# Two of eight basis products stored beside the rows, and gathered with them

## The chip, the cores and the metric

One core of a Trainium2 chip runs the whole program. The metric is the device time of one execution in microseconds; the kernel before took 3762.98 us, the median of three runs (3758.79 to 3763.75).

## The reference

Four graph layers follow each other over N = 50,000 nodes of 128 features and 50,000 edges sorted by destination; each adds its result to x and normalises the sum. The third and fourth are the ones touched here:

```python
x = _layernorm(x + _L2_gnn_ref(x, edge_index), axis=-1)
x = _layernorm(x + _L3_gnn_ref(x, edge_index, ...), axis=-1)

# _L2: agg = segment_sum(x[src] * norm); h = 0.9 * agg + 0.1 * x; x + relu(h)
# _L3:
w_rel = (comp @ weight.reshape(B, D_NODE * D_OUT)).reshape(R, D_NODE, D_OUT)
srcs_dense = jnp.einsum('nd,rdo->rno', vfts, w_rel)
srcs = alphas[rels] * srcs_dense[rels, src]
vrps = vrps.at[dst].add(srcs)
vrps = vrps.at[dst].add(dsts[dst])        # dsts = vfts @ update
```

With B = 8 basis matrices of 128 x 128 and R = 16 relations, the message of an edge is the sum over the bases b of coef[edge, b] * (x[src] @ weight[b]), where coef is alpha times a row of `comp`.

## The kernel before

The nodes, and the edges in their sorted order, are cut into 98 groups of G = 4 tiles of 128 rows. The program runs six stages one after the other, with a barrier between: set-up, the first layer (names `gin_`), two stages of the second (`gcn_`), the propagation of the third (`appnp_`, the function `propagate` with a number as `keep`), the messages (`msg_`), and a collecting stage (`col_`). `propagate` is used twice: for the second half of layer two (`bias_form`) and for layer three. Tables of rows between the stages lie in HBM; `x3_t` holds the result of layer three, 128 floats a row.

Every stage is a software pipeline written out by hand. Each engine runs its own loop (`sweep`, L48) over steps s, and in a step does the part with lag k for group s - k. The first ten steps are peeled, the rest runs as a loop unrolled by eight. Engines meet through semaphores; an engine's instructions run in the order in which its `step` function writes them, so that order is the order of its queue.

In the propagation POOL gathers four tiles of 128 source rows per group (`idx_gather`, L394) into a ring of eight slots. PE adds them up by destination (`window_sums`, L425): for each tile two products with 0/1 matrices (three where `win_off` says so) and one with the identity for the node's own row. ACT scales the node's row (L1166) and the sums (L1175), takes the root (L1180), normalises into `yo` (L1157) and issues the store (L1150). DVE mixes, takes the statistics, and compares indices to make the 0/1 matrices (L473).

In the messages (L1256) POOL gathers the source rows of four edge tiles into `xs` (four slots). PE turns them (L1377), ACT copies the turned rows to `xsT` (L1427). A one-hot row of the relation, turned and multiplied by a small table, gives eight coefficients per edge (`coef`). Then, for each tile, PE multiplies the turned rows by all eight bases in two products of 512 columns (L1402) into `rel[t % 2]`, two buffers of PSUM. DVE takes bases 0 to 3: two scalings (L1498) and two fused multiply-adds (L1502) into `even` and `odd`. ACT takes bases 4 to 7 into `parts` (L1447). POOL adds two halves of `parts` (L1350), and DVE makes the message of the group in three sums of 512 columns (L1518), one after each of three tiles of the next group. SP stores it. What holds PE back is L1399 and L1400: the buffer of tile t must be free of tile t - 2.

```python
pe.wait_ge(acc, DV * (G * q + t - 1))
pe.wait_ge(scaled, (B - DV) * (G * q + t - 1))
```

The collecting stage reads `x3_t` and the messages in order, turns the node's rows (L1603), and sums the messages by destination.

## Time and profile before

| what | value |
|---|---|
| median of three runs | 3762.98 us |
| profiled execution, its own time | 3756.05 us |
| its span, mean granted clock | 3754.3 us, 0.936 |
| PE, DVE, POOL, ACT busy | 83%, 69%, 69%, 65% |
| stretch of the last propagation | 1960 to 2520 us |
| stretch of the messages | 2520 to 3362 us |
| HBM traffic | 124 GB/s over the span |

The profile is of one execution. The shares are averages over all stages; the table by stretch and the timelines below them show single stages. An `x_t` in the trace is the table `x3_t` (numbers in names are left out). One float32 product of the program appears as two records of PE, one turn (a transpose) as one.

### The profile page before, as it was taken

To read this page: it belongs to the slowest core of one execution; us is meant where nothing else is said; L and a number is where in the kernel's file an instruction comes from. 1 tells how busy PE (TensorE), PEld (TensorE's weight loads), DVE (VectorE), ACT (ScalarE), POOL (GpSimd) and SP (SyncE) were. 2 spreads that over 40 slices of the span, in tenths; PEclk is the share of its full clock that TensorE was granted. 3 is DMA by queue.
4 is the path that set the end of the run, shared out by engine and by line. 5 is a ranking of instruction groups with operands and counts; after the bars stand their busy time and mean duration, and the time that the engine had idled before them with its cause. 6 is when DMAs were issued, how large, how long until landed. Compare 5 with 4: busy or idle time off the path is not lost. (4 is left out here: it accounts for less than half of the span.)

```text
span 3754.3 us, 93543 instructions
## 1 busy us (share of the span) xinstructions
PE 3102.9 (83%) x18787; PEld 2429.1 (65%) x18788; DVE 2600.6 (69%) x9547; ACT 2446.0 (65%) x7362; POOL 2579.9 (69%) x2512
## 2 busy tenths in 40 slices
PE   0999999949999994776655776749999999979997
PEld 0788888838888884666655666644444444439897
DVE  3588888843344334777765777756888888877888
ACT  0477777746666664777765777765666666645777
POOL 3766676437666636777757777758888888845665
PEclk9999999979999997888978888879999999989999
DMA  2344444334444436666644555532222222226775
GB/s 54 82 118 119 118 118 118 101 95 133 133 133 131 130 90 173 201 202 192 202 134 132 153 148 151 149 103 57 66 62 62 66 62 62 66 68 184 222 222 170
DMA packets 741313, 467.83 MB, mean 125 GB/s; under 512 B 53347, under 2 KB 709518, under 8 KB 741102
## 3 DMA queue, kind: packets, MB, share of 16 engines
q1 hardware_dynamic: 419246, 207.71, 19.5%
q0 software_dynamic: 63296, 129.40, 13.2%
q10 hardware_dynamic: 258560, 128.39, 11.7%
q8 instruction: 73, 1.20, 0.1%
q14 instruction: 138, 1.13, 0.1%
HBM read 311.03 MB, written 154.25 MB: 124 GB/s over the span
## 5 line engine op out<-in xcount | busy, mean ns | idle before, releaser
L1402 PE MATMUL msg_rel<-msg_relw,msg_xsT 128*128 128x512 f32 x1568 | 724.9, 606 | 7.4 <-DVE msg_odd L1502 1.8
L435 PE MATMUL gcn_sums<-gcn_ring,gcn_sel 128*128 x3344 | 520.1, 298 | 241.3 <-ACT gcn_v L1175 74.8
L1447 ACT ACTIVATE msg_parts<-msg_rel,msg_coef 128x128 f32<-128x128 f32 x1568 | 446.9, 368 | 298.1 <-PE msg_rel L1402 298.1
L435 PEld LDWEIGHTS gcn_sums<-gcn_ring,gcn_sel 128*128 128x128 f32 x3344 | 465.4, 208 | 262.8 <-issue 259.2
L1402 PEld LDWEIGHTS msg_rel<-msg_relw,msg_xsT 128*128 128x128 f32 x1568 | 282.4, 190 | 373.6 <-issue 235.6
L405 POOL DMA_INDIRECT gin_ring<-in_x,gin_idx x352 | 392.0, 1114 | 150.4 <-issue 113.3
L473 DVE TENSOR_TENSOR gcn_sel<-dst_win,gcn_line 128x1024 f32<-128x1024 f32 (+1 forms) x222 | 254.0, 1155 | 330.3 <-PE gcn_sums L435 330.3
L435 PE MATMUL appnp_sums<-appnp_ring,appnp_sel 128*128 x1672 | 314.8, 321 | 186.1 <-ACT appnp_v L1175 82.7
L405 POOL DMA_INDIRECT msg_xs<-x_t,msg_sidx x352 | 397.7, 1130 | 94.6 <-issue 94.5
L405 POOL DMA_INDIRECT gcn_ring<-y_t,gcn_idx x352 | 335.8, 954 | 142.5 <-issue 106.1
L405 POOL DMA_INDIRECT gcn_ring<-yz_t,gcn_idx x352 | 350.9, 997 | 101.3 <-issue 92.6
L405 POOL DMA_INDIRECT appnp_ring<-y_t,appnp_idx x352 | 350.9, 997 | 101.3 <-issue 92.6
L435 PEld LDWEIGHTS appnp_sums<-appnp_ring,appnp_sel 128*128 128x128 f32 x1672 | 269.9, 226 | 203.9 <-issue 201.7
L435 PE MATMUL gin_sums<-gin_ring,gin_sel 128*128 x1672 | 260.0, 281 | 52.5 <-DMA gin_ring<-in_x,src_idx 33.5
L435 PE MATMUL col_sums<-col_ring,col_sel 128*128 x1672 | 260.8, 282 | 26.5 <-DVE col_sel L482 12.7
L435 PEld LDWEIGHTS gin_sums<-gin_ring,gin_sel 128*128 128x128 f32 x1672 | 223.6, 194 | 58.7 <-issue 57.7
L1350 POOL TENSOR_TENSOR msg_parts<-msg_parts 128x1024 f32<-128x1024 f32 x98 | 231.7, 2365 | 29.8 <-ACT msg_parts L1447 28.3
L435 PEld LDWEIGHTS col_sums<-col_ring,col_sel 128*128 128x128 f32 x1672 | 226.0, 197 | 30.8 <-issue 30.4
L1498 DVE TENSOR_SCALAR msg_even<-msg_rel,msg_coef 128x128 f32<-128x128 f32 x392 | 134.1, 342 | 151.6 <-PE msg_rel L1402 151.6
L984 PEld LDWEIGHTS gcn_zp<-cw,gcn_hT 128*128 128x128 f32 x1568 | 190.4, 192 | 48.1 <-issue 48.1
L1175 ACT ACTIVATE appnp_v<-appnp_sums,appnp_dscale 128x128 f32<-128x128 f32 x392 | 110.8, 364 | 148.8 <-PE appnp_sums L439 140.3
L1175 ACT ACTIVATE gcn_v<-gcn_sums,gcn_dscale 128x128 f32<-128x128 f32 x392 | 111.0, 365 | 144.2 <-PE gcn_sums L439 128.6
(236 smaller groups left out, 7819.7 us busy)
## 6 DMA issues: line engine op xcount, KB each, us to landing
y_t<-gin_yo ACTq DMA_DIRECT2D x98, 256.0 KB, 2.6
gcn_yin<-y_t SPq DMA_DIRECT2D x98, 256.0 KB, 2.9
yz_t<-gcn_yo ACTq DMA_DIRECT2D x98, 256.0 KB
gcn_yin<-yz_t SPq DMA_DIRECT2D x98, 256.0 KB, 3.1
gcn_rin<-y_t SPq DMA_DIRECT2D x98, 256.0 KB, 3.9
y_t<-gcn_yo ACTq DMA_DIRECT2D x98, 256.0 KB
appnp_yin<-y_t SPq DMA_DIRECT2D x98, 256.0 KB
x_t<-appnp_yo ACTq DMA_DIRECT2D x98, 256.0 KB
```

The costliest lines, as they stand in the source:

```text
L405: nc.gpsimd.indirect_dma_start(out=tabs[0][:, m * G + t, 0:D], out_offset=None, in_=tabs[1][:, :], in_offset=bass.IndirectOffsetOnAxis(ap= ...
L435: ins = nc.tensor.matmul(sums[t], sel[:, i * G + t, :], rows[:, bass.ds(((where[t] + i) & last) * (D + 1), sums[t].shape[-1])], start=(i = ...
L473: return nc.vector.tensor_tensor(sel[:, first:first + n, :], dst_win[:, bass.ds(q * (G * WIN) + first, n)].unsqueeze(2).to_broadcast([P, n ...
L984: ins = nc.tensor.matmul(zp[:, t, :], hT[b][:, h, t * P:(t + 1) * P], cw2[:, h, :], start=(h == 0), stop=(h == H2 - 1))
L1175: nc.scalar.activation(v[b][:, t, :], sums[b][:, t, :], ACT.Copy, scale=dscale[:, bass.ds(q * G + t, 1)]).then_inc(v_ready, 1)
L1350: nc.gpsimd.tensor_tensor(half, half, parts[w][:, 2:4, :, :], ALU.add).then_inc(rested, 1)
L1402: ins = nc.tensor.matmul(rel[t % 2][:, h * B // 2:(h + 1) * B // 2, :].rearrange("p b d -> p (b d)"), xsT[:, c, t * P:(t + 1) * P], relw[: ...
L1447: nc.scalar.activation(parts[c][:, i - DV, t, :], rel[t % 2][:, i, :], ACT.Copy, scale=coef[:, c, t, i:i + 1]).then_inc(scaled, 1)
L1498: ins = nc.vector.tensor_scalar(to, rel[t % 2][:, i, :], coef[:, c, t, i:i + 1], None, ALU.mult)
```

## The change

The propagation of layer three gets three more parts per group, with lags 9 and 10 behind the sums' own: PE turns the normalised rows (TURN), ACT copies them to `xT`, PE multiplies each tile by bases 0 and 1 (PROD, 256 columns), and ACT and DVE each copy the products of two tiles into columns 128 to 383 of `yo` (TAKE). The store writes rows of 384 floats and comes at lag 11 in place of 9; `yo` has four buffers in place of two. The basis matrices `relw` are loaded in the set-up and stay.

The messages gather rows of 384 floats, with eight slots. PE multiplies by six bases, in a product of 256 columns and one of 512. DVE has four fused operations per tile: bases 2 and 3 from PSUM, added to `parts` 0 and 1, then bases 0 and 1 from the gathered row. POOL's addition is gone; the three sums of 512 columns take `even` + `odd`, `parts` 2 and `parts` 3. A gather now waits for DVE too, and PE for two of DVE's four operations on tile t - 2 in place of all.

```diff
+    MOVED = 2
+    XW = (MOVED + 1) * D
...
+    x3_t = table("x3_t", XW)
...
+                for h in range(2):
+                    weight(relw[:, h * B // 2:(h + 1) * B // 2, :],
+                           rel_w[h * B // 2:(h + 1) * B // 2].rearrange("b d o -> d b o"))
...
+          Y = 2 if bias_form else 4
...
-            LOAD, SEL, SUM, SCALE, MIX, STAT, ROOT, SHIFT, NORM, STORE = 1, 1, 2, 3, 4, 5, 6, 7, 8, 9
+            LOAD, SEL, SUM, SCALE, MIX, STAT, ROOT, SHIFT, NORM = 1, 1, 2, 3, 4, 5, 6, 7, 8
+            TURN, PROD, TAKE, STORE = (NORM, NORM, NORM, 9) if bias_form else (9, 9, 10, 11)
+            DEEP = HEAD if bias_form else HEAD + UNROLL
...
+                    if not bias_form and on(TURN):
+                        q, b = s - TURN, (m - TURN) % Y
+                        pe.wait_ge(y_ready, G * (q + 1))
+                        if on(TURN + 1):
+                            pe.wait_ge(xT_ready, q)
+                        for t in range(G):
+                            ins = nc.tensor.transpose(xTp[:, t * P:(t + 1) * P], yo[b][:, t, 0:D], ident[:])
+                        ins.then_inc(turned, 1)
...
+                    if not bias_form and on(PROD):
+                        q, b = s - PROD, (m - PROD) % 2
+                        pe.wait_ge(xT_ready, q + 1)
+                        if on(PROD + 2):
+                            pe.wait_ge(p_low, q - 1)
+                            pe.wait_ge(p_high, q - 1)
+                        for t in range(G):
+                            ins = nc.tensor.matmul(pp[b][:, t, :], xT[b][:, t * P:(t + 1) * P],
+                                                   relw[:, 0:MOVED, :].rearrange("p b d -> p (b d)"), start=True,
+                                                   stop=True)
+                        ins.then_inc(p_done, 1)
...
+                        if not bias_form:
+                            act.wait_ge(p_low, q + 1)
+                            act.wait_ge(p_high, q + 1)
                         act.dma_start(grouped(to_t, q), yo[b][:]).then_inc(y_out[b], 16)
...
+                    if not bias_form and on(TURN):
+                        q, b = s - TURN, (m - TURN) % 2
+                        act.wait_ge(turned, q + 1)
+                        if on(TURN + 2):
+                            act.wait_ge(p_done, q - 1)
+                        nc.scalar.copy(xT[b][:], xTp[:]).then_inc(xT_ready, 1)
...
+                    if not bias_form and on(TAKE):
+                        q, b, y = s - TAKE, (m - TAKE) % 2, (m - TAKE) % Y
+                        act.wait_ge(p_done, q + 1)
+                        nc.scalar.copy(yo[y][:, 0:G // 2, D:XW], pp[b][:, 0:G // 2, :]).then_inc(p_low, 1)
...
+                    if not bias_form and on(TAKE):
+                        q, b, y = s - TAKE, (m - TAKE) % 2, (m - TAKE) % Y
+                        dve.wait_ge(p_done, q + 1)
+                        nc.vector.tensor_copy(yo[y][:, G // 2:, D:XW], pp[b][:, G // 2:, :]).then_inc(p_high, 1)
...
-          SLOTS = 4
+          SLOTS = RING
...
+            low, high = slice(MOVED, B // 2), slice(B // 2, B)
...
-            HOT, TURN, COEF, REL, REST, FINAL, STORE = 1, 2, 3, 4, 5, 6, 7
-            WEIGHTS = 11
+            HOT, TURN, COEF, REL, FINAL, STORE = 1, 2, 3, 4, 5, 6
+            WEIGHTS = 9
...
+                            pool.wait_ge(acc, DV * G * (s - SLOTS + 1))
                             pool.sem_inc(turn, 1)
-                        idx_gather(pool, s, m, slot, sidx, (xs, x3_t), idx_in, src_in[slot], turn)
-                    if on(REST):
-                        q, w = s - REST, (m - REST) % 4
-                        pool.wait_ge(scaled, (B - DV) * G * (q + 1))
-                        half = parts[w][:, 0:2, :, :]
-                        nc.gpsimd.tensor_tensor(half, half, parts[w][:, 2:4, :, :], ALU.add).then_inc(rested, 1)
-                sweep(step, REST)(pool)
+                        idx_gather(pool, s, m, slot, sidx, (xs, x3_t), idx_in, src_in[slot], turn, XW)
+                sweep(step, 0)(pool)
...
-                                pe.wait_ge(acc, DV * (G * q + t - 1))
+                                pe.wait_ge(acc, DV * (G * q + t - 2) + DV - MOVED)
                                 pe.wait_ge(scaled, (B - DV) * (G * q + t - 1))
-                            for h in range(2):
+                            for part in (low, high):
                                 ins = nc.tensor.matmul(
-                                    rel[t % 2][:, h * B // 2:(h + 1) * B // 2, :].rearrange("p b d -> p (b d)"),
+                                    rel[t % 2][:, part, :].rearrange("p b d -> p (b d)"),
                                     xsT[:, c, t * P:(t + 1) * P],
-                                    relw[:, h * B // 2:(h + 1) * B // 2, :].rearrange("p b d -> p (b d)"),
-                                    start=True, stop=True)
...
+                                    relw[:, part, :].rearrange("p b d -> p (b d)"), start=True, stop=True)
...
+                                dve.wait_ge(src_in[slot], base[slot] + nth(q, slot, SLOTS, 16 * G))
                             dve.wait_ge(rel_done, G * q + t + 1)
-                            for i in range(DV):
-                                to = (even, odd)[i % 2][c][:, t, :]
-                                if i < 2:
-                                    ins = nc.vector.tensor_scalar(to, rel[t % 2][:, i, :], coef[:, c, t, i:i + 1], None,
-                                                                  ALU.mult)
-                                else:
-                                    dve.wait_ge(acc, DV * (G * q + t) + i - 1)
-                                    ins = nc.vector.scalar_tensor_tensor(
-                                        out=to, in0=rel[t % 2][:, i, :], scalar=coef[:, c, t, i:i + 1], in1=to,
-                                        op0=ALU.mult, op1=ALU.add)
+                            for n, i in enumerate((2, 3, 0, 1)):
+                                to = (even, odd)[n % 2][c][:, t, :]
+                                if n == 0:
+                                    dve.wait_ge(scaled, (B - DV) * (G * q + t) + 2)
+                                elif n >= 2:
+                                    dve.wait_ge(acc, DV * (G * q + t) + n - 1)
+                                made = rel[t % 2][:, i, :] if i >= MOVED else xs[:, slot * G + t, (i + 1) * D:(i + 2) * D]
+                                ins = nc.vector.scalar_tensor_tensor(
+                                    out=to, in0=made, scalar=coef[:, c, t, i:i + 1],
+                                    in1=parts[c][:, n, t, :] if n < 2 else to, op0=ALU.mult, op1=ALU.add)
...
-                                dve.wait_ge(rested, q + 1)
-                                terms = mo[b], parts[w][:, t - 1, :, :]
+                                dve.wait_ge(scaled, (B - DV) * G * (q + 1))
+                                terms = mo[b], parts[w][:, t + 1, :, :]
...
-                        sp.dma_start(xin[:, m, :, :], grouped(x3_t, s)).then_inc(x_in[m], 16)
+                        sp.dma_start(xin[:, m, :, :], grouped(x3_t, s)[:, :, 0:D]).then_inc(x_in[m], 16)
```

How the rows of three queues change, in steps of the peeled part. **ACT in the last propagation**, one step of the loop (`appnp_v` are the scaled sums, `rs` the root, `pp` the products, `xTp` the turned rows). Before:

```order
L1150 DMA x_t<-appnp_yo 128x4x128
L1157 ACTIVATE appnp_yo<-appnp_u,appnp_nm,appnp_rd 128x128 x4
L1166 ACTIVATE appnp_xr<-appnp_yin,appnp_rscale 128x128 x4
L1175 ACTIVATE appnp_v<-appnp_sums,appnp_dscale 128x128 x4
L1180 ACTIVATE appnp_rs<-appnp_rv 128x4
```

Now:

```order
L1188 DMA x_t<-appnp_yo 128x4x384
L1195 ACTIVATE appnp_yo<-appnp_u,appnp_nm,appnp_rd 128x128 x4
L1202 COPY appnp_xT<-appnp_xTp 128x512
L1210 ACTIVATE appnp_xr<-appnp_yin,appnp_rscale 128x128 x4
L1219 ACTIVATE appnp_v<-appnp_sums,appnp_dscale 128x128 x4
L1224 ACTIVATE appnp_rs<-appnp_rv 128x4
L1228 COPY appnp_yo<-appnp_pp 128x2x256
```

The copy of the turned rows stands between norm and residual, and the copy of the products last in the step, directly ahead of the next step's store.

**DVE in the messages**, the four small operations of one tile and the sum that follows them. Before:

```order
L1498 TENSOR_SCALAR msg_even<-msg_rel,msg_coef 128x128
L1498 TENSOR_SCALAR msg_odd<-msg_rel,msg_coef 128x128
L1502 SCALAR_TENSOR_TENSOR msg_even<-msg_rel,msg_coef,msg_even 128x128
L1502 SCALAR_TENSOR_TENSOR msg_odd<-msg_rel,msg_coef,msg_odd 128x128
L1518 TENSOR_TENSOR msg_mo<-msg_even,msg_odd 128x512
```

Now:

```order
L1548 SCALAR_TENSOR_TENSOR msg_even<-msg_rel,msg_coef,msg_parts 128x128
L1548 SCALAR_TENSOR_TENSOR msg_odd<-msg_rel,msg_coef,msg_parts 128x128
L1548 SCALAR_TENSOR_TENSOR msg_even<-msg_xs,msg_coef,msg_even 128x128
L1548 SCALAR_TENSOR_TENSOR msg_odd<-msg_xs,msg_coef,msg_odd 128x128
L1564 TENSOR_TENSOR msg_mo<-msg_even,msg_odd 128x512
```

All four small operations are fused now; the first two take a part of ACT's, the last two read `xs`.

**PE in the messages**, from one group's turns on. Before (the row of x8 holds the products of the group's four tiles):

```order
L1377 MATMUL msg_xT_p<-ident,msg_xs 128x128 x4
L1383 MATMUL msg_hot_p<-ident,msg_hot 64x128
L1392 MATMUL msg_coef_p<-msg_table,msg_hotT 128x32
L1402 MATMUL msg_rel<-msg_relw,msg_xsT 128x512 x8
L1377 MATMUL msg_xT_p<-ident,msg_xs 128x128 x4
```

Now:

```order
L1423 MATMUL msg_xT_p<-ident,msg_xs 128x128 x4
L1429 MATMUL msg_hot_p<-ident,msg_hot 64x128
L1438 MATMUL msg_coef_p<-msg_table,msg_hotT 128x32
L1448 MATMUL msg_rel<-relw,msg_xsT 128x256
L1448 MATMUL msg_rel<-relw,msg_xsT 128x512
```

Of the rows now, the last two are one tile's and come four times. Turning, hot row and coefficients stay; each tile's products go from 1024 to 768 columns.

## Rows read from the trace of the kernel before

**Rows 1.** busy time of each engine by stretch: the last propagation, then the messages; us, busy (records)

```profile
1960.00:2520.00 560.00, 366.69 (x2456) 348.85 (x2456) 393.62 (x1575) 389.61 (x1286) 402.36 (x437) 0.84 0.50 140
2520.00:3362.00 842.00, 809.56 (x2265) 370.70 (x2265) 668.83 (x1973) 517.14 (x1867) 698.37 (x539) 0.98 0.23 62
```

**Rows 2.** timeline of one group of the messages; start us, us, engine, line, op

```profile
3003.56 0.35 DVE L1498 TENSOR_SCALAR msg_even<-msg_rel,msg_coef 128x128 f32<-128x128 f32 x1 [1.47 <-PE msg_rel L1402]
...
3004.60 1.32 DVE L1518 TENSOR_TENSOR msg_mo<-msg_even,msg_odd 128x512 f32<-128x512 f32 x1
...
3005.50 0.19 PEld L1402 LDWEIGHTS msg_rel<-msg_relw,msg_xsT 128*128 128x128 f32 x1 [0.24 <-issue]
...
3005.84 0.34 DVE L1498 TENSOR_SCALAR msg_even<-msg_rel,msg_coef 128x128 f32<-128x128 f32 x1
3005.93 0.19 PEld L1402 LDWEIGHTS msg_rel<-msg_relw,msg_xsT 128*128 128x128 f32 x1 [0.24 <-issue]
...
3006.88 0.68 DVE L1518 TENSOR_TENSOR msg_mo<-msg_mo,msg_parts 128x512 f32<-128x512 f32 x1
...
3007.01 0.30 PEld L1402 LDWEIGHTS msg_rel<-msg_relw,msg_xsT 128*128 128x128 f32 x2 [0.89 <-DVE msg_odd L1502]
...
3007.48 0.34 DVE L1498 TENSOR_SCALAR msg_even<-msg_rel,msg_coef 128x128 f32<-128x128 f32 x1
...
3008.83 0.60 PE L1377 MATMUL msg_xT_p<-ident,msg_xs 128*128 128x128 f32 x4
...
3009.81 7.46 PE L1402 MATMUL msg_rel<-msg_relw,msg_xsT 128*128 128x512 f32 x16
...
3011.83 1.14 ACT L1447 ACTIVATE msg_parts<-msg_rel,msg_coef 128x128 f32<-128x128 f32 x4 [0.97 <-PE msg_rel L1402]
3011.83 0.35 DVE L1498 TENSOR_SCALAR msg_even<-msg_rel,msg_coef 128x128 f32<-128x128 f32 x1 [1.47 <-PE msg_rel L1402]
```

**Rows 3.** groups of instructions in the messages, 2900 to 3300 us; busy us, mean ns

```profile
L405 POOL DMA_INDIRECT msg_xs<-x_t,msg_sidx x195 | 220.2, 1129 | 52.5 <-issue 52.5
...
L1350 POOL TENSOR_TENSOR msg_parts<-msg_parts 128x1024 f32<-128x1024 f32 x48 | 113.4, 2362 | 0.8
...
L1518 DVE TENSOR_TENSOR msg_mo<-msg_even,msg_odd 128x512 f32<-128x512 f32 x48 | 63.5, 1322 | 0.0
```

**Rows 4.** the same view in the last propagation, 2100 to 2400 us: POOL's gathers

```profile
L405 POOL DMA_INDIRECT appnp_ring<-y_t,appnp_idx x229 | 228.0, 995 | 65.9 <-issue 59.8 <-POOL appnp_idx L399 4.8 <-PE appnp_sums L439 1.2
```

**Rows 5.** timeline of the last propagation, ACT

```profile
2304.48 0.88 ACT L1175 ACTIVATE appnp_v<-appnp_sums,appnp_dscale 128x128 f32<-128x128 f32 x3 [0.23 <-PE appnp_sums L439]
...
2305.59 1.65 ACT L1157 ACTIVATE appnp_yo<-appnp_u,appnp_nm,appnp_rd 128x128 f32<-128x128 f32 x4
...
2307.13 1.28 ACT L1166 ACTIVATE appnp_xr<-appnp_yin,appnp_rscale 128x128 f32<-128x128 f32 x4
```

**Rows 6.** timeline of the collecting stage: PE's weight loads and ACT

```profile
3501.32 0.47 PEld L1603 LDWEIGHTS col_xTp<-ident,col_xc 128*128 128x128 f32 x4
...
3502.07 0.59 ACT L1648 COPY col_xT<-col_xTp 128x512 f32<-128x512 f32 x1 [0.41 <-PE col_xTp L1603]
...
3502.55 0.60 ACT L1654 ACTIVATE col_rl<-col_sums 128x512 f32<-128x512 f32 x1
3502.76 0.38 ACTq L1630 DMA_DIRECT2D out<-col_yo  x1
...
3503.35 1.65 ACT L1637 ACTIVATE col_yo<-col_u,col_nm,col_rs 128x128 f32<-128x128 f32 x4 [0.19 <-issue]
...
3504.44 0.47 PEld L1603 LDWEIGHTS col_xTp<-ident,col_xc 128*128 128x128 f32 x4
```

**Rows 7.** POOL's narrow gathers over the whole span: 98 and 16 rows each

```profile
L249 POOL DMA_INDIRECT wrows<-dst_rows,wki x12 | 12.5, 1043 | 11.4 <-DVEq L323 8.1 <-issue 3.4
...
L1332 POOL DMA_INDIRECT msg_rs<-x_t,src_idx x1 | 0.9, 917 | 33.6 <-POOLq L93 33.6
```

**Rows 8.** DMA queues, 2100 to 2400 us: ACT's stores; packets, MB, share of 16 engines

```profile
q10 hardware_dynamic: 30096, 14.95, 16.7%
```

64 lines of the change are left out of this document (34 added, 30 removed).

## The prediction

> **What bounds the kernel now.** I read the page's shares first (83% PE, 69% DVE, POOL and the rest between), which decide nothing, since they average over five stages. The table by stretch does: two stages are touched. The last propagation takes about 560 us with no compute engine over 72% busy, the messages about 842 us with PE at 96% [rows 1].
>
> *The messages.* The timeline of one group [rows 2] gives the period: DVE begins tile 0 at 3003.56 and again at 3011.83, 8.27 us later, 98 times. The loop that sets it runs over DVE and PE. The two buffers of `rel` let PE start tile 3 only when DVE has finished tile 1 (PE's load at 3007.01, after 0.89 us of waiting for DVE): 3.45 us after DVE began the group, 1.32 us of it the first final sum. Tile 3 then takes PE 1.82 us (to 3008.83), turning, hot row and coefficients 0.98 (to 3009.81), tile 0 of the next group 2.02 until DVE and ACT can begin. 3.45 + 1.82 + 0.98 + 2.02 = 8.27. POOL is close behind: four gathers of 1.13 + 0.27 us and its sum of 2.36 us [rows 3] make 8.0.
>
> *The last propagation.* 229 gathers in 300 us are 57.25 groups, 5.24 us each [rows 4]. POOL is busy or issuing for 228.0 + 65.9 of the 300 us, and waits for nobody worth naming: its four gathers of 1.28 us and the index copies are the bound. ACT's queue holds, from the first scaling of a group at 2304.48 over norm (2305.59) and residual (2307.13, 1.28 long), 3.93 us of work [rows 5].
>
> **The change, part by part**, against the profiled execution (span 3754.3, own time 3756.05; the median of the three runs, 3762.98, is 7 above it).
>
> *Messages, PE.* A tile's eight weight-halves of 128 columns become six: 256 + 512 columns in place of 2 x 512. One record of 512 columns is 0.43 us apart from the next (3005.50 and 3005.93) [rows 2] and a 512 is two records, so a tile loses 0.43 us by proportion of columns.
>
> *Messages, DVE.* Still four operations a tile, but all of them fused, two reading gathered rows in SBUF. The sums of 512 stay three. The first sum was 1.32 us beside POOL's addition, where the others took 0.68 [rows 2]; with POOL's addition gone I take 0.60 from start to start for all (3006.88 to 3007.48), and 0.26 for each small one ((3006.88 - 3005.84) / 4). I take the same for those from SBUF: not shown, bounded below by 0.13 us less work and above by the two-input case in the rivals; the nearest row is the fused one.
>
> *Messages, the loop again.* PE now needs only DVE's first two operations of tile 1: 1.64 us (tile 0 and a sum) + 0.26 + 0.34 + 0.05 to release = 2.29. Tile 3: 1.82 - 0.43 = 1.39. The rest of PE 0.98. Tile 0: 2.02 - 0.43 = 1.59. New is a wait: DVE's first operation reads ACT's second part, so it starts 0.26 + 0.36 + 0.05 = 0.67 after ACT does. Sum 6.92 us, for 8.27: **-1.35 us x 98 = -132 us**. ACT (517 of 842 us busy, 5.1 us a group) and DVE (669, so 6.6, less the 0.64 of the first sum) fit [rows 1]. What is queued behind DVE's new wait are its final sums, which have a step of slack. Bounds of the period: PE's own work, 4 x 1.28 + 0.98 = 6.1, and 7.5 from the gathers, below.
>
> *Messages, gathers.* POOL issues as many, each of three times the bytes, and waits for DVE too, with eight slots in place of four. Cost of one issue: a row count of 16 against 98 moves it only from 0.917 to 1.043 us [rows 7], so it is nearly a fixed price, and I take 1.13 + 0.27: 5.6 us a group, covered by the loop of 6.9. If each row were worked as three, 256 more at (1.043 - 0.917) / 82 = 1.5 ns add 0.39: 4 x 1.79 = 7.2, 7.5 with the index copies. Both ends stay for the range. The traffic is 1.05 MB in 6.9 us, 150 GB/s, about what the last propagation moves now, 140 GB/s [rows 1].
>
> *Messages, ends.* The load of the basis matrices moves to the set-up on SP's queue, ahead of the store of the destination rows, which has some us of slack before POOL's first gather there; at the start of the messages the first product waits for the third group's gathers, not for weights. Both nothing; if the cover went, two issues of about 0.5 us. At the end POOL's last addition (2.36 us) [rows 3] no longer stands before the final sums, and the pipeline is a step shorter: -3 us.
>
> *Propagation, PE.* A group gains four turns and four products of 256 columns. The collecting stage runs the same turns and window sums at full pace: 3501.32 to 3504.44, 3.12 us [rows 6]. Products: 4 x 2 x 0.21 = 1.71. Together 4.83, and some 0.1 for the few groups with a third window: 4.95, under 5.24.
>
> *Propagation, DVE.* One copy of 512 columns, about 0.6 us, to 394 busy us of 560, 3.7 a group [rows 1]: covered.
>
> *Propagation, ACT.* This is the new bound. To 3.93 us come the copy of the turned rows, 0.48 from start to start (3502.07 to 3502.55) [rows 6], and the copy of half the products, which stands directly ahead of the store in the queue. The store now waits for this copy's end (0.60, and 0.05), is issued (0.38), and the norm starts 0.21 later (3502.76 to 3503.35: 0.59) [rows 6]. 3.93 + 0.48 + 0.65 + 0.59 = 5.65 us, for 5.24: **+0.41 x 98 = +40 us**. Queued behind that wait are norm, turned copy, residual and scaling, and for the scaling PE's sums wait two steps on. Below, POOL's 5.24 is the floor (0). Above: every ACT operation at its full duration and nothing overlapped, about 6.2; and the stores triple. They hold 16.7% of the DMA engines now [rows 8], 50% by bytes, which brings the stage's 0.50 share [rows 1] to 0.83 and can make gathers land late: 6.3 for both.
>
> *Propagation, ends.* Two more steps to drain and a store of 768 KB in place of 256: +5 us.
>
> *A rule of the skill.* The final sum beside POOL's addition took 1.32 us on average, the same sums elsewhere 0.68 [rows 2, 3], and 16 fused operations now read SBUF on one or both inputs. The Trainium skill, SBUF — State Buffer, section Who interferes with whom, says that a DVE instruction with two SBUF inputs and a GpSimd instruction that reads SBUF exclude each other, whichever comes second being blocked. By that rule the 0.64 us saved on the first sum agrees with the trace, and it speaks against the change, since eight operations a group now have two SBUF inputs; it is the last rival.
>
> Sum: -132 - 3 + 40 + 5 = **-90 us**: 3666 for the profiled execution, **3673 us** for the median.
>
> **The rivals.**
>
> *The propagation pays more* (period 6.3): +104 in place of +40, so 3737. For it: three queues (POOL 5.24, ACT 5.65, PE 4.95) within 15% of each other, cross-waits, DMA near 0.8. Against: as soon as ACT is the bound, POOL can run ahead by the ring's eight slots, and a late landing is hidden.
>
> *The gathers bind the messages* at 7.5 us: (7.5 - 8.27) x 98 = -75, sum -33, 3730. For: three times the bytes. Against: the nearly flat price above [rows 7].
>
> *Better:* POOL stays the bound of the propagation (0) and the messages come near PE's own 6.1, say 6.4: -183, sum -181, 3582. For: ops from SBUF may be shorter. Against: ACT's chain, which has no slack for a wait.
>
> *The change undoes itself* by some mixture of the above, within 8 us of before: it needs both of the first two at their worst.
>
> *Slower:* the new fused operations with two SBUF inputs and POOL's gathers block one another. Place: DVE in the messages. Price: what the first sum paid beside POOL's addition, 1.32 - 0.68 = 0.64 us, once per gather, 4 x 0.64 = 2.6: period 9.5, +119; with the propagation's +45 and -3 it is 3924. It decides from a period of 7.85, about 0.9 us of blocking a group. Against it: the sum at 3006.88, with two SBUF inputs, took 0.68 with gathers all around it. The Trainium skill's rule above is this rival's source.
>
> **How the numbers follow.** The forecast has 0.50, the dear propagation 0.17, the gathers 0.12, the better case 0.12, the blocking 0.06, no change 0.03. 0.2% (some 8 us) is about what a measurement of this kernel can tell from no change. Faster: nearly all of the first four less a tail of 0.05 where two of them meet: 0.86. Same 0.04. Slower 0.10. The range runs from between the better case and the forecast, 3595, past the dear propagation and the gathers with a little on top, 3750.
>
> **What would show it.** After: the messages' DVE starts of tile 0 some 6.9 us apart, the first final sum at 0.68, gathers still near 1.1 us, DVE waiting for ACT's parts once a group. In the propagation ACT without idle time but for the stall at the store, a period of 5.65, POOL now waiting. Wrong if gathers take 1.5 us or more, if fused operations from SBUF take over 0.5, if PE in the propagation waits for gathers' landing, or if the propagation's period stays at 5.24 or goes beyond 6.3.

## The result, and the profile after

The changed kernel took 3813.23 us (median of four runs, 3809.34 to 3813.7), the kernel before 3761.92 beside it (3758.79 to 3763.75): ratio 1.0136, 95% interval 1.0124 to 1.0148. It is slower, by 51 us, where 90 us less had been forecast; the profiled execution has a span of 3807.6 us.

The two stages went opposite ways. Busy time of each engine by stretch, in the columns of [rows 1]: the last propagation, then the messages.

```profile
1975.00:2700.00 725.00, 552.64 (x3632) 495.72 (x3632) 447.84 (x1670) 478.41 (x1470) 385.90 (x437) 0.95 0.55 178
2700.00:3420.00 720.00, 670.33 (x2265) 363.39 (x2265) 611.55 (x1972) 516.84 (x1867) 480.79 (x441) 0.98 0.51 143
```

The messages, 2522.8 to 3369.4 in the kernel before, last from 2699.2 to 3423.3: 847 us became 724, a gain of 122.5. The propagation, 1972.7 to 2522.8 before, now lasts from 1974.7 to 2699.2: 550 us became 724.5, a loss of 174. No compute engine is over 77% busy in it, so no engine became too slow there: the timelines show two that wait for each other.

**The propagation.** ACT's timeline over one group (start us, us, engine, line, op, and in brackets the idle time before it):

```profile
2303.85 0.58 ACT L1228 COPY appnp_yo<-appnp_pp 128x512 f32<-128x512 f32 x1
2306.04 0.38 ACTq L1188 DMA_DIRECT2D x_t<-appnp_yo  x1
2306.54 1.65 ACT L1195 ACTIVATE appnp_yo<-appnp_u,appnp_nm,appnp_rd 128x128 f32<-128x128 f32 x4 [2.11 <-DVE appnp_yo L1295]
2308.09 0.56 ACT L1202 COPY appnp_xT<-appnp_xTp 128x512 f32<-128x512 f32 x1
```

DVE's timeline over the same time:

```profile
2301.34 0.69 DVE L1261 SCALAR_TENSOR_TENSOR appnp_u<-appnp_xr,appnp_v 128x512 f32<-128x512 f32 x1 [2.47 <-ACT appnp_yo L1195]
...
2303.90 1.21 DVE L481 TENSOR_TENSOR appnp_sel<-dst_win,appnp_line 128x1024 f32<-128x1024 f32 x1
...
2305.13 0.66 DVE L1295 COPY appnp_yo<-appnp_pp 128x512 f32<-128x512 f32 x1
...
2308.32 0.69 DVE L1261 SCALAR_TENSOR_TENSOR appnp_u<-appnp_xr,appnp_v 128x512 f32<-128x512 f32 x1 [2.45 <-ACT appnp_yo L1195]
```

The reader is to see two engines that take turns. DVE's step begins with the mix at 2301.34 and ends with its copy of the products, last in its queue, at 2305.79: 4.45 us, in which ACT has run out of work (its own copy ended at 2304.43). Then ACT's store, which waits for both copies, is issued at 2306.04 (0.25 later); the norm, queued behind it, starts at 2306.54 (0.50) and takes 1.65; and only 0.13 after its end, at 2308.32, does DVE's next mix start, having waited 2.45. 4.45 + 0.25 + 0.50 + 1.65 + 0.13 = 6.98 us. Each engine works, in turn, on what the other waits for.

Why does the mix wait for the norm? `u` has four buffers. The mix of group s - 4 writes the buffer that the norm of group s - 8 reads, in the same step, so it waits for that norm (`dve.wait_ge(y_ready, G * (q - 3))`, unchanged by the diff). The view of all waits, 2100 to 2600 us (us in total, times, longest), shows how often each of the two had to wait:

```profile
DVE appnp_u L1261 <- ACT appnp_yo L1195: 171.8, 71, 2.7
ACT appnp_yo L1195 <- DVE appnp_rd L1251: 139.5, 65, 2.7
ACT appnp_yo L1195 <- DVE appnp_yo L1295: 10.5, 5, 2.1
```

500 us are some 72 groups: nearly every one has both waits. (In 65 of 70 the profile names the small copy to `rd`, which DVE starts right behind its copy of the products. It is not what the norm needs: the norm of this step reads the `rd` of DVE's step before, made some 7 us earlier. What holds it is the store ahead of it in the queue, with its wait for the products, L1295.) The first link, the mix's wait for the norm, was there before. The same view of the kernel before, 2100 to 2400 us:

```profile
DVE appnp_u L1213 <- ACT appnp_yo L1157: 43.9, 33, 1.7
```

There the store ahead of the norm waited for nothing of DVE's, so the norm did not have to wait for the end of DVE's step. The link cost DVE idle time, and the period was still the 5.24 us of POOL's work [rows 4]. The change closed the circle through the store.

The period over the whole stage I read from the first and last start of the mix, 97 groups apart. After, and then before:

```profile
L1261 DVE SCALAR_TENSOR_TENSOR appnp_u<-appnp_xr,appnp_v x98: 691/693/766, 2000.2 to 2670.8; 128x512 f32<-128x512 f32 x98
```

```profile
L1213 DVE SCALAR_TENSOR_TENSOR appnp_u<-appnp_xr,appnp_v x98: 678/693/758, 1997.3 to 2508.0; 128x512 f32<-128x512 f32 x98
```

(2670.8 - 2000.2) / 97 = 6.91 us, for 5.27. That is 1.65 x 97 = 160 of the 174 us. Of the rest, 13.6 us are the pipeline's end: 28.4 us from the last mix to the stage's end in place of 14.8. Most of that does not come from the circle: it is 26.0 us in the first experiment below, which cuts the circle.

**The messages.** DVE over one group (first operation of tile 0, the first sum, second operation of tile 1, tile 0 again), then PE's loads of tile 3 and of the next tile 0:

```profile
3002.31 0.35 DVE L1548 SCALAR_TENSOR_TENSOR msg_even<-msg_rel,msg_coef,msg_parts 128x128 f32<-128x128 f32 x1 [0.81 <-ACT msg_parts L1492]
...
3003.35 0.69 DVE L1564 TENSOR_TENSOR msg_mo<-msg_even,msg_odd 128x512 f32<-128x512 f32 x1
...
3004.22 0.35 DVE L1548 SCALAR_TENSOR_TENSOR msg_odd<-msg_rel,msg_coef,msg_parts 128x128 f32<-128x128 f32 x1
...
3009.31 0.35 DVE L1548 SCALAR_TENSOR_TENSOR msg_even<-msg_rel,msg_coef,msg_parts 128x128 f32<-128x128 f32 x1 [0.80 <-ACT msg_parts L1492]
```

```profile
3004.69 0.73 PEld L1448 LDWEIGHTS msg_rel<-relw,msg_xsT 128*128 128x128 f32 x4 [0.92 <-ACT msg_parts L1492]
...
3007.06 0.73 PEld L1448 LDWEIGHTS msg_rel<-relw,msg_xsT 128*128 128x128 f32 x4
```

The period is 7.00 here (3002.31 to 3009.31), for 8.27 in [rows 2]. DVE frees tile 1's buffer at 3004.57 with its second operation, and PE's load of tile 3 comes at 3004.69, 2.38 after DVE began. (The profile puts that load's wait down to ACT, whose part on tile 1 had ended at 3004.08; the one that came last was DVE.) Further, from there to tile 0's load at 3007.06 are 2.37; from there to DVE's start 2.25. The first sum takes 0.69, where it took 1.32 beside POOL's addition [rows 2, 3].

### The profile page after: what moved, and what is told of

It reads as the page before. It is cut to its first block and busy times, and to the rows that moved or that the text cites. A ratio compares the mean times of both kernels' runs of the same rounds, so it can differ in the third digit from the quotient of the medians.

```text
span 3807.6 us, 96596 instructions
## 1 busy us (share of the span) xinstructions
PE 3161.9 (83%) x19963; PEld 2582.2 (68%) x19964; DVE 2592.1 (68%) x9645; ACT 2536.6 (67%) x7558; POOL 2340.2 (61%) x2414
## 3 DMA queue, kind: packets, MB, share of 16 engines
q10 hardware_dynamic: 258560, 179.77, 14.8%
## 5 line engine op out<-in xcount | busy, mean ns | idle before, releaser
L443 PEld LDWEIGHTS gcn_sums<-gcn_ring,gcn_sel 128*128 128x128 f32 x3344 | 476.2, 213 | 252.5 <-issue 249.2
L1448 PE MATMUL msg_rel<-relw,msg_xsT 128*128 128x256 f32 (+1 forms) x1568 | 585.7, 506 | 27.5 <-DVE msg_odd L1548 4.9
L413 POOL DMA_INDIRECT msg_xs<-x_t,msg_sidx x352 | 429.5, 1220 | 153.9 <-issue 103.5
L1448 PEld LDWEIGHTS msg_rel<-relw,msg_xsT 128*128 128x128 f32 x1568 | 275.1, 190 | 261.8 <-ACT msg_parts L1492 168.3
L413 POOL DMA_INDIRECT appnp_ring<-y_t,appnp_idx x352 | 338.7, 962 | 182.3 <-issue 106.2
L443 PE MATMUL appnp_sums<-appnp_ring,appnp_sel 128*128 x1672 | 284.4, 296 | 173.7 <-DVE appnp_sel L490 93.8
L443 PEld LDWEIGHTS appnp_sums<-appnp_ring,appnp_sel 128*128 128x128 f32 x1672 | 238.2, 201 | 198.8 <-issue 194.9
L1195 ACT ACTIVATE appnp_yo<-appnp_u,appnp_nm,appnp_rd 128x128 f32<-128x128 f32 x392 | 161.4, 482 | 196.2 <-DVE appnp_rd L1251 180.8
L1261 DVE SCALAR_TENSOR_TENSOR appnp_u<-appnp_xr,appnp_v 128x512 f32<-128x512 f32 x98 | 68.1, 695 | 240.9 <-ACT appnp_yo L1195 219.2
L1171 PE MATMUL appnp_pp<-relw,appnp_xT 128*128 128x256 f32 x784 | 194.4, 392 | 10.5 <-ACT appnp_xT L1202 9.6
```

The source lines that it names most:

```text
L413: nc.gpsimd.indirect_dma_start(out=tabs[0][:, m * G + t, 0:width], out_offset=None, in_=tabs[1][:, :], in_offset=bass.IndirectOffsetOnAxis ...
L443: ins = nc.tensor.matmul(sums[t], sel[:, i * G + t, :], rows[:, bass.ds(((where[t] + i) & last) * (D + 1), sums[t].shape[-1])], start=(i = ...
L1171: ins = nc.tensor.matmul(pp[b][:, t, :], xT[b][:, t * P:(t + 1) * P], relw[:, 0:MOVED, :].rearrange("p b d -> p (b d)"), start=True, stop= ...
L1195: nc.scalar.activation(yo[b][:, t, 0:D], u[c][:, t, :], ACT.Identity, bias=nm[d][:, t:t + 1], scale=rd[d][:, t:t + 1]).then_inc(y_ready, 1)
L1261: nc.vector.scalar_tensor_tensor(out=u[c][:], in0=xr[:, c, :, :], scalar=(1.0 - keep) / copies, in1=v[b][:], op0=ALU.mult, op1=ALU.add).th ...
L1448: ins = nc.tensor.matmul(rel[t % 2][:, part, :].rearrange("p b d -> p (b d)"), xsT[:, c, t * P:(t + 1) * P], relw[:, part, :].rearrange("p ...
```

## The experiments

Each kernel was timed in turn with the kernel before on the same chip; the ratios are to that. "Period" is read as above: between the mixes in the propagation, between the first final sums in the messages.

### Taking the copy out of DVE's tail

```diff
+                    if not bias_form and on(TAKE):
+                        q, b, y = s - TAKE, (m - TAKE) % 2, (m - TAKE) % Y
+                        dve.wait_ge(p_done, q + 1)
+                        nc.vector.tensor_copy(yo[y][:, G // 2:, D:XW], pp[b][:, G // 2:, :]).then_inc(p_high, 1)
                     if on(MIX):
...
-                    if not bias_form and on(TAKE):
-                        q, b, y = s - TAKE, (m - TAKE) % 2, (m - TAKE) % Y
-                        dve.wait_ge(p_done, q + 1)
-                        nc.vector.tensor_copy(yo[y][:, G // 2:, D:XW], pp[b][:, G // 2:, :]).then_inc(p_high, 1)
```

> One edit to the changed kernel: in the last propagation DVE copies its half of the products right behind the first shift operation of its step, while it waits for ACT's norm, in place of last in the step. Theory A (a loop over ACT and DVE: norm, DVE's whole step with the copy last, store, norm; it closes because DVE's mixing needs the buffer of u that this step's norm frees, and the store ahead of the norm waits for DVE's copy): the loop opens, the store waits only for ACT's own copy, the period falls from 6.97 to the 5.65 us that the prediction had: 98 x 1.3 = about 130 us off 3813, so 3680 to 3700. Theory B (the stage is dear because of what three engines and the DMA carry in it, whatever the order): nothing is carried less, under 15 us off, so 3798 or more.

Measured: 3692.45 us (3687.46 to 3697.39), ratio 0.9824 (0.9805 to 0.9843); period (2550.6 - 1993.0) / 97 = 5.75. The four lines give back 121 us, and the change is faster than the kernel before. DVE copies as much as it did, so its work was not the matter; where the copy stands was. ACT's timeline now has the stall that the prediction had named:

```profile
2302.74 0.58 ACT L1228 COPY appnp_yo<-appnp_pp 128x512 f32<-128x512 f32 x1
2303.55 0.38 ACTq L1188 DMA_DIRECT2D x_t<-appnp_yo  x1
2304.15 1.65 ACT L1195 ACTIVATE appnp_yo<-appnp_u,appnp_nm,appnp_rd 128x128 f32<-128x128 f32 x4 [0.82 <-issue]
```

The copy ends at 2303.32, the store follows 0.23 later and the norm 0.60 after that. In 2100 to 2400 us (some 52 groups) ACT waits nowhere but ahead of its norm, with 0.7 us besides these two:

```profile
ACT appnp_yo L1195 <- issue: 32.3, 44, 0.8
ACT appnp_yo L1195 <- DVE appnp_rd L1251: 7.0, 9, 0.8
```

So with the circle open ACT's own queue sets the period, as the prediction had it.

### Cutting the circle at the other link

```diff
-            u = [sb(f"u{i}", [P, G, D]) for i in range(4)]
+            U = 4 if bias_form else 8
+            u = [sb(f"u{i}", [P, G, D]) for i in range(U)]
...
-                        if on(MIX + 4):
-                            dve.wait_ge(y_ready, G * (q - 3))
+                        w = (m - MIX) % U
+                        if on(MIX + U):
+                            dve.wait_ge(y_ready, G * (q - U + 1))
```

> One edit to the changed kernel: the last propagation has eight buffers of u in place of four, so that DVE's mixing needs a norm of four steps ago; the copy stays last in DVE's step. Theory A: the same loop is cut at its other link. What is left is DVE's whole step, the store, and ACT's step up to the root over two steps: (5.3 + 0.3 + 0.5 + 4.6) / 2 = 5.4, under ACT's own 5.65, so about the time of the first experiment, 3680 to 3710. If only the place of the copy mattered and not the buffers of u, no change: 3813. Theory B: no change, 3813.

Measured: 3683.03 us (3679.38 to 3688.12), ratio 0.9795 (0.9776 to 0.9813), period (2544.7 - 1995.9) / 97 = 5.66. The copy is last in DVE's step as in the change; what is gone is only the mix's wait for the norm. Two edits that have nothing in common but the circle end within 10 us of each other, and both far from the change.

### At the third link

```diff
-            TURN, PROD, TAKE, STORE = (NORM, NORM, NORM, 9) if bias_form else (9, 9, 10, 11)
+            TURN, PROD, TAKE, STORE = (NORM, NORM, NORM, 9) if bias_form else (9, 9, 10, 12)
...
-          Y = 2 if bias_form else 4
+          Y = 2 if bias_form else 8
```

> The changed kernel with the propagation's store one step later (lag 12 in place of 11) and eight buffers of yo in place of four; nothing else. Theory A: the store then waits for a copy that DVE finished a step earlier, the loop is cut at a third link, and the time falls as with the other two cuts: 3665 to 3695, period 5.5 to 5.7. Rival B (DVE has too much work in its step, and the order of the two engines costs nothing): 3813, no change.

Measured: 3671.93 us (3669.17 to 3672.87), ratio 0.9765 (0.9749 to 0.9782), period (2535.1 - 1998.4) / 97 = 5.53. This cut is worth 11 to 21 us more than the other two, and ACT's own stall is gone too: the store no longer waits for the copy just ahead of it. (The eight buffers of `yo` go with the later store; they were not tried without it.) ACT's timeline:

```profile
2302.17 0.38 ACTq L1188 DMA_DIRECT2D x_t<-appnp_yo  x1
2302.27 0.87 ACT L1219 ACTIVATE appnp_v<-appnp_sums,appnp_dscale 128x128 f32<-128x128 f32 x3
...
2303.11 0.60 ACT L1228 COPY appnp_yo<-appnp_pp 128x512 f32<-128x512 f32 x1
2303.58 1.67 ACT L1195 ACTIVATE appnp_yo<-appnp_u,appnp_nm,appnp_rd 128x128 f32<-128x128 f32 x4
```

The store is issued while the scaling of the sums still runs, and the norm comes 0.47 after the copy's start, where it came 1.41 after it in the first experiment.

### Making the suspected link longer

```diff
-                        nc.vector.tensor_copy(yo[y][:, G // 2:, D:XW], pp[b][:, G // 2:, :]).then_inc(p_high, 1)
+                        nc.vector.tensor_copy(yo[y][:, G // 2:, D:XW], pp[b][:, G // 2:, :]).then_inc(twice, 1)
+                        dve.wait_ge(twice, q + 1)
+                        nc.vector.tensor_copy(yo[y][:, G // 2:, D:XW], pp[b][:, G // 2:, :]).then_inc(p_high, 1)
```

> The changed kernel with DVE's copy of the products issued twice one after the other, last in its step as before. Theory A: the copy lies in the loop, so the period grows by one copy with its wait, 0.55 to 0.7 us, x 98: 3867 to 3882. Rival (the copy is covered, as the prediction had it, and another wait makes the propagation longer): within 10 us of 3813.

Measured: 3878.04 us (3869.55 to 3880.72), ratio 1.0309 (1.0292 to 1.0326): 65 us above the change, and the period went from 6.91 to (2734.1 - 1994.9) / 97 = 7.62. DVE was idle 2.4 us a group in the change, and yet 0.7 us of work more in its step cost 0.7 us a group. In a circle idle time is no cover.

### All of the copying on DVE

The first experiment's edit, and DVE also makes ACT's copy:

```diff
-                        nc.vector.tensor_copy(yo[y][:, G // 2:, D:XW], pp[b][:, G // 2:, :]).then_inc(p_high, 1)
+                        nc.vector.tensor_copy(yo[y][:, 0:G // 2, D:XW], pp[b][:, 0:G // 2, :]).then_inc(p_low, 1)
+                        nc.vector.tensor_copy(yo[y][:, G // 2:, D:XW], pp[b][:, G // 2:, :]).then_inc(p_high, 1)
...
-                        nc.scalar.copy(yo[y][:, 0:G // 2, D:XW], pp[b][:, 0:G // 2, :]).then_inc(p_low, 1)
```

> The first experiment, and DVE copies both halves of the products; ACT none, so that no copy of ACT's stands ahead of the store. Theory A with ACT as the next bound: ACT's queue is 3.93 + 0.48 + 0.59 = 5.0, under POOL's 5.24; DVE carries 3.7 + 1.2 = 4.9. The period falls to about 5.3, 35 us below the first experiment: 3645 to 3665. If ACT's own copy and the wait for it were not the bound in the first experiment, both times agree. Theory B: DVE now carries more, slower than the first experiment.

Measured: 3704.12 us (3696.8 to 3709.31), ratio 0.9844 (0.9825 to 0.9863), period (2570.3 - 2001.3) / 97 = 5.87: a miss by 39 to 59 us, and 12 us slower than the first experiment, which the expectation had only under its Theory B. ACT is relieved, but DVE's step is not much shorter than ACT's was. Its two copies take, in 2200 to 2500 us (busy us, mean ns, idle before):

```profile
L1251 DVE COPY appnp_yo<-appnp_pp 128x512 f32<-128x512 f32 x52 | 35.8, 688 | 20.6 <-PE appnp_pp L1171 20.6
L1252 DVE COPY appnp_yo<-appnp_pp 128x512 f32<-128x512 f32 x52 | 35.4, 680 | 0.0
```

In some stretches the period is 5.31 with DVE's instructions end to end, where the expectation had 4.9 for DVE's work; in others the first copy waits for PE's products and holds all that is queued behind it. I had counted DVE's work too low, and had not asked what it waits for at the head of its step. The two causes were not separated further.

### The messages' sums behind other tiles

The sum after tile 0 lies on the loop (DVE must get to tile 1's first two operations before PE may start tile 3); behind tiles 1, 2 and 3 none does.

```diff
-                        if on(FINAL) and t < 3:
+                        if on(FINAL) and t > 0:
...
-                            if t == 0:
+                            if n == 0:
```

(with n = t - 1 in place of t in what follows.)

> One edit to the changed kernel: in the messages the three final sums stand behind tiles 1, 2 and 3 in place of 0, 1 and 2; the propagation is untouched. It tests the loop of the messages as the prediction had it (DVE's first two operations of tile 1, PE's tile 3, turns, PE's tile 0, ACT's second part, DVE's tile 0), which now lacks one sum of 0.60 us: period 7.00 to 6.4, 98 x 0.6 = 59 us off, so 3755. If PE or the gathers (4 x 1.5 and the index copies, 6.2 to 6.4) bind instead: 6.4 to 7.0, less than 59. If DVE's total work bound it, no change.

Measured: 3779.38 us (3770.59 to 3783.99, six runs), ratio 1.0051 (1.0034 to 1.0068), 34 us under the change; period in the messages (3379.5 - 2731.6) / 97 = 6.68, for 7.02. That is a third of a microsecond of the 0.60 expected, and 34 us of the 59. Its timeline names the next link, ACT, which the expectation had not among those that could bind:

```profile
3000.17 2.43 ACT L1492 ACTIVATE msg_parts<-msg_rel,msg_coef 128x128 f32<-128x128 f32 x8 [0.54 <-PE msg_rel L1448]
```

```profile
3002.12 0.35 DVE L1548 SCALAR_TENSOR_TENSOR msg_even<-msg_rel,msg_coef,msg_parts 128x128 f32<-128x128 f32 x1 [0.16 <-ACT msg_parts L1492]
```

ACT makes the parts of tiles 0 and 1 without a pause, and DVE's first operation on tile 1 now waits for one of them. It starts 0.51 us after DVE's operation before it (3001.61), where 0.26 is the distance between two that do not wait: 0.25 us, what is missing of the 0.60. That this wait keeps the rest of the gain is read from the timeline, not tried.

### The edits together

The copy at the head, eight buffers of `u` and the later sums, each as in its diff above:

```diff
+            U = 4 if bias_form else 8
...
+                    if not bias_form and on(TAKE):
+                        q, b, y = s - TAKE, (m - TAKE) % 2, (m - TAKE) % Y
                     if on(MIX):
...
+                        if on(FINAL) and t > 0:
```

> DVE's copy of the products goes ahead of its mix, u has eight buffers, and the messages' final sums stand behind tiles 1, 2 and 3 (the first three experiments' edits together). Theory A (the stretch of the propagation is held by the loop store, norm, mix, copy; cutting it twice gives no more than cutting it once, since ACT's own work of about 5.65 us a group is the next bound): 3683 less the 34 us that the later sums gave = 3650, range 3640 to 3660, propagation period 5.65, messages period 6.68. Rival (each cut leaves a part of the loop, so that they add up): propagation period 5.4, 3625.

Measured: 3653.37 us (3648.43 to 3654.04), ratio 0.9715 (0.9699 to 0.9731). The second cut of the circle gave nothing over the first (period (2546.5 - 1995.1) / 97 = 5.68), as expected.

Then, on top of it, ACT's copy of the products between that of the turned rows and the residual (its last place in the step falls away):

```diff
                         nc.scalar.copy(xT[b][:], xTp[:]).then_inc(xT_ready, 1)
+                    if not bias_form and on(TAKE):
+                        q, b, y = s - TAKE, (m - TAKE) % 2, (m - TAKE) % Y
+                        act.wait_ge(p_done, q + 1)
+                        nc.scalar.copy(yo[y][:, 0:G // 2, D:XW], pp[b][:, 0:G // 2, :]).then_inc(p_low, 1)
                     if on(SUM):
```

> As the run before, and ACT's copy of half the products stands between the copy of the turned rows and the residual, so that the store at the head of the next step no longer waits for it. If ACT is the bound of the propagation as the prediction's sum has it (5.65 with 0.65 for the copy's end ahead of the store), the period falls by about 0.25 us, the gap between the copy's end and the store: 5.4, so 3625, range 3615 to 3635. If the store's wait is not what ACT loses there (the gap moves to another operation), 3650 as the run before. If POOL's issue of gathers (5.24 us a group in the kernel before) or PE is right behind, 3635 to 3645.

Measured: 3639.39 us (3633.54 to 3643.67), ratio 0.968 (0.9663 to 0.9696): 14 us of the 25. Period (2536.1 - 1995.7) / 97 = 5.57. The first theory's size is off, and the time is in the range of the last alternative, that POOL or PE is right behind. POOL, 2200 to 2500 us:

```profile
L413 POOL DMA_INDIRECT appnp_ring<-y_t,appnp_idx x218 | 218.0, 1000 | 68.9 <-issue 64.4 <-PE appnp_sums L447 4.5
...
L407 POOL COPY appnp_idx<-src_idx 128x8 int32 x27 | 7.2, 268 | 7.4 <-PE appnp_sums L447 7.3
```

218.0 + 64.4 + 7.2 = 290 of 300 us are its gathers, their issue and the index copies, 5.3 us a group (54.5 groups); it waits for others for 12. That is close to the bound of [rows 4]. But PE, the first busy time in the same stretch, is nearly as full:

```profile
2200.00:2500.00 300.00, 283.63 (x1997) 263.60 (x1996) 248.69 (x923) 263.51 (x813) 224.02 (x245) 0.98 0.76 235
```

That is 5.2 us a group of PE's work, and what POOL waits for is PE's sums. Which of the two sets the period of 5.5 in this stretch no run separates.

With the store a step later as well, on top of all these:

```diff
+            TURN, PROD, TAKE, STORE = (NORM, NORM, NORM, 9) if bias_form else (9, 9, 10, 12)
...
+          Y = 2 if bias_form else 8
```

> All edits so far in one: both copies of the products early in their engines' steps, eight buffers of u, the store a step later with eight of yo, the messages' sums behind tiles 1 to 3. Theory: with the loop cut and ACT's gap at the store gone, POOL's own work is the bound of the propagation again (its gathers and index copies take about 5.3 us a group in the runs that were not held by the loop, against a period of 5.46 with ACT's copy early), so at most 14 us are left: 3625 to 3640. Rival (ACT's queue still is the bound, at 5.4 or less by its own durations): 3615 or less.

Measured: 3645.35 us (3638.0 to 3648.61), ratio 0.9717 (0.9672 to 0.9762), period (2536.3 - 1998.8) / 97 = 5.54: nothing over the kernel before it, and 5 us above the range. ACT's queue as the bound, the rival, would have given 3615 or less. That agrees with POOL as the bound, and with PE as well.

And only the two smallest edits on the changed kernel, the later store and the later sums:

```diff
+            TURN, PROD, TAKE, STORE = (NORM, NORM, NORM, 9) if bias_form else (9, 9, 10, 12)
...
+          Y = 2 if bias_form else 8
...
+                        if on(FINAL) and t > 0:
```

> The changed kernel with only two edits: the propagation's store a step later (eight buffers of yo), and the messages' final sums behind tiles 1, 2 and 3. Theory: the two stages are apart, so the gains add up: 3672 less 34 = 3638, range 3630 to 3648. If POOL or DVE carry something over between the stages it is outside this.

Measured: 3639.2 us (3638.54 to 3640.68), ratio 0.9703 (0.966 to 0.9746); periods (2529.9 - 1996.4) / 97 = 5.50 and (3240.9 - 2593.2) / 97 = 6.68. The gains add up, this version is as fast as those with all the edits, and it beats both kernels: 3% under the kernel before, with a handful of lines changed from one that is 1.4% above it.

### What holds a gather's issue

In the messages of the change three gathers of four take 1.34 us to issue and the fourth 0.94. Those of 1.34 start while a final sum runs (the one below 0.17 us after the sum at 3003.35):

```profile
3002.27 0.94 POOL L413 DMA_INDIRECT msg_xs<-x_t,msg_sidx  x1 [1.13 <-DVE msg_odd L1548]
...
3003.52 1.34 POOL L413 DMA_INDIRECT msg_xs<-x_t,msg_sidx  x1 [0.30 <-issue]
```

The first edit issues each sum of 512 columns as four of 128:

```diff
-                            nc.vector.tensor_tensor(mo[b][:], terms[0][:], terms[1], ALU.add).then_inc(final, 1)
+                            for i in range(G):
+                                nc.vector.tensor_tensor(mo[b][:, i, :], terms[0][:, i, :], terms[1][:, i, :],
+                                                        ALU.add).then_inc(final, 1)
```

> The changed kernel with each final sum of 512 columns in the messages issued as four sums of 128 columns. Question: why three of four gathers of a group take 1.34 us to issue in the messages, where one takes 0.94. Theory S (a gather's issue is held while one long DVE operation with two SBUF inputs runs, and short ones leave it gaps): gathers' median back to 0.94 to 1.05. Rival (it is DVE's reading from SBUF as such, whatever the length): median stays above 1.25. Time: DVE's work in the messages becomes 16 x 0.26 + 12 x 0.26 + 0.23 = 7.5 us a group, the bound, for a period of 7.0: 3813 + 49 = 3862, range 3850 to 3875, under either theory, as POOL's own time is under that.

Measured: 3886.64 us (3884.67 to 3892.33), ratio 1.0366 (1.0319 to 1.0413), outside the range; the messages' period is 7.8, not 7.5. Neither number of the expectation came: over the stage the median is 1.06, above theory S's 0.94 to 1.05 and far below the rival's 1.25. Theory S falls on the single gathers, since those beside a train of four sums are held longer than before, and the mean in 2900 to 3300 us stays near the change's 1228 ns, at 1222:

```profile
3001.93 1.75 POOL L413 DMA_INDIRECT msg_xs<-x_t,msg_sidx  x1 [0.30 <-issue]
3001.98 0.88 DVE L1565 TENSOR_TENSOR msg_mo<-msg_mo,msg_parts 128x128 f32<-128x128 f32 x4
...
3003.82 0.88 DVE L1565 TENSOR_TENSOR msg_mo<-msg_mo,msg_parts 128x128 f32<-128x128 f32 x4
...
3003.98 1.55 POOL L413 DMA_INDIRECT msg_xs<-x_t,msg_sidx  x1 [0.30 <-issue]
```

0.72 us of the train were left at 3003.98, and the gather took 0.61 over its 0.94. Back to back, four short operations leave no gap. The 24 us beyond the forecast of the time were not traced to one wait: DVE idles for ACT's parts (28 us in 400) and PE for DVE (34), in places for some us.

The second gives the sum the fused form:

```diff
-                            nc.vector.tensor_tensor(mo[b][:], terms[0][:], terms[1], ALU.add).then_inc(final, 1)
+                            nc.vector.scalar_tensor_tensor(out=mo[b][:], in0=terms[0][:], scalar=1.0, in1=terms[1],
+                                                           op0=ALU.mult, op1=ALU.add).then_inc(final, 1)
```

> The changed kernel with each final sum of the messages in the fused form (times 1.0, plus the other term) in place of the plain sum: same operands, same 512 columns. Question left by the run with sums of 128: which DVE operations hold a gather's issue. Theory F (it is the plain two-tensor form; the fused small ones, that also read two SBUF tiles, were never seen to hold one in the messages): gathers that start beside a sum take 0.94 to 1.0, mean of all under 1.0. Theory P (any form with two SBUF inputs that is running when the gather starts; in the propagation gathers of 1.35 and 1.43 start inside the fused operation of 512 columns): those beside a sum stay at 1.3 to 1.4, mean 1.2. Time: 3813 within 10 us under either, since POOL is not what binds the messages there.

Measured: 3808.77 us (3806.41 to 3811.79), ratio 1.0132 (1.0115 to 1.0148), and theory P holds: the form makes no difference. Gathers of the change, then of this kernel, over the stage (min/median/max ns):

```profile
L413 POOL DMA_INDIRECT msg_xs<-x_t,msg_sidx x352: 940/1334/1588, 2755.4 to 3363.9; - x176
```

```profile
L413 POOL DMA_INDIRECT msg_xs<-x_t,msg_sidx x352: 940/1333/1588, 2753.9 to 3362.4; - x176
```

## Why the prediction was wrong

**The step that failed** is "Propagation, DVE. One copy of 512 columns, about 0.6 us, to 394 busy us of 560, 3.7 a group [rows 1]: covered". The size was right (0.66) and the cover was taken from a share of busy time. The copy had to be followed to who waits for it. The diff says so: the store waits for `p_low` and for `p_high`. The prediction worked the first wait out, since ACT's copy stands ahead of the store in the same queue, and passed over the second, which comes at the end of DVE's step of 4.45 us. Behind the store is the norm, and who waits for the norm is the mix, by the four buffers of `u`; that link had 43.9 us of waiting in 300 in the profile before. The period went to 6.91, beyond the 6.3 that the prediction had named as a sign of being wrong. Three experiments cut the circle at three links and give 5.53 to 5.75 us a group; one makes a link 0.7 longer and the period grows by 0.71. This is shown.

**The propagation's sum** was right for a kernel without the circle. 5.65 us with ACT as the bound was forecast; 5.66 and 5.75 were measured in the first two cuts, and 3683 and 3692 us in all for the 3673 forecast. Its term for the stall at the store was 0.65 + 0.59 from the copy's start to the norm's; in the first experiment these are 0.58 + 0.23 and 0.60. +40 us was the term and +160 came; for the ends +5 was the term and +14.5 came, some 11 of them also with the circle cut. Two smaller sizes were low: DVE's 3.7 us a group is its share of the whole stretch, filling and draining counted in, and in the middle of the stage it was 3.9 (225 busy us for the 57.25 groups of [rows 4]); PE's 4.95 became 5.2. Neither decided the time of the change.

**The messages** were right in mechanism: forecast 6.92, measured 7.00 in the timeline, with 2.38 for the 2.29 up to PE's load of tile 3, 2.37 for 1.39 + 0.98, and 2.25 for 1.59 + 0.67. Over the whole stage they gave 122.5 us of the 135 forecast (-132 and -3). First sum to first sum, the period was (3359.4 - 2565.2) / 97 = 8.19 before and (3414.1 - 2733.6) / 97 = 7.02 after: the starting value 8.27, read from one group [rows 2], was 0.08 above the mean and the forecast 0.10 below, so that the loop gave 114 us for 132. The ends gave 9 for 3, 8 of them ahead of the first sum, where the pipeline is a step shorter. A loop read from one group wants its mean beside it.

**The gathers' price** was right: 0.94 us for rows of 1536 bytes, as for the shortest before. 1.13 on average [rows 3] became 1.23; nearly all that is above 0.94 falls on gathers that start beside a final sum. The rival of a price per byte is refuted.

**The rival that ends slower** had the right sign and the wrong place. It forecast 9.5 us a group from DVE and POOL blocking one another in the messages. What it rested on is there, on POOL's side: three gathers a group are held by 0.4 us, and DVE's fused operations take 0.34 to 0.35 us whether they read PSUM or gathered rows. It is 1.2 us a group at most, and POOL has slack there, since it still waits for DVE; that it costs the stage nothing follows from that and was not tried.

**The dear propagation**, at 6.3 for crossed waits and a full DMA, named crossed waits without saying which. Its DMA half is refuted. In the version with two edits the stage moves 219 GB/s at a DMA share of 0.72, and PE never waits for a gather's landing between 2100 and 2500 us; its windows:

```profile
1960.00:2500.00 540.00, 473.09 (x3365) 443.33 (x3366) 417.92 (x1533) 438.65 (x1357) 402.22 (x437) 0.94 0.72 219
```

**The small terms.** The load of the basis matrices in the set-up cost nothing that shows: the second layer's second part starts at 793.9 us, for 794.1 before. The propagation starts at 1974.7 for 1972.7, but in the experiments, whose program is the same up to there, that start lies anywhere from 1968.2 to 1976.5, so a few us between two kernels say nothing. The collecting stage, 384 us, did not change.

## What to carry to other kernels

Where a change hangs a new wait on an engine's last operation of a step, follow the wait all the way round: who is queued behind the waiting instruction, who waits for that, and whether that one is the engine you started from. If it is, the two steps add up however idle both engines are, and a busy share is no cover. Such a circle is cheap to open once seen: move the operation to the head of its step, use the result a step later, or give the buffer that closes it more copies; one cut is enough, and here the one that also removed a wait for the instruction just ahead was the best.
